# Wq and Wk loaded with their bias columns behind W1, their product moved ahead of the first convolution, and the head of a fused graph kernel reordered

## What was changed

Wq and Wk come in arrays widened by a bias column and a zero column; they are loaded directly behind W1, and the loads of the second pair go behind them. The product `mT` takes the place of the second `warm_up`, ahead of the first convolution, and its extra column gives Wk^T bq, so that four of the ten small bias products fall away. W2 is no longer scaled in a VectorE pass of its own: ScalarE scales as it copies the high part, and VectorE scales and subtracts in one instruction, a slice at a time. Instructions of the head change places on ScalarE, VectorE and GpSimd; the repeated iteration is the same.

```diff
             load_adj(pair(0))
             load_x(pair(0))
-            load_adj(pair(1))
             for dc in range(DC):
                 sp.dma_start(w1T[:, dc, :], w1[:, dc, :]).then_inc(w1_landed[dc], 16)
+            sp.dma_start(wq[:, :, :], wq_bq).then_inc(wqk_landed, 16)
+            sp.dma_start(wk[:, :, :], wk_bk).then_inc(wqk_landed, 16)
+            load_adj(pair(1))
+            sp.dma_start(b1_rows[:, :], b1.partition_broadcast(P)).then_inc(b1_landed, 16)
             load_x(pair(1))
-            sp.dma_start(b1_rows[:, :], b1.partition_broadcast(P)).then_inc(b1_landed, 16)
-            sp.dma_start(wq_nat[:, :, :], wq_w).then_inc(wqk_landed, 16)
-            sp.dma_start(wk_nat[:, :, :], wk_w).then_inc(wqk_landed, 16)
...
             def bias_products():
                 pe.wait_ge(bw2_ready, 1)
-                pe.wait_ge(bqk_landed, 32)
-                for col, w, b in ((0, wk_nat, bq_col), (2, wq_nat, bk_col)):
-                    for dc in range(DC):
-                        for oc in range(DC):
-                            pe.matmul(b_attn[:, col + dc:col + dc + 1], w[:, oc, dc * P:(dc + 1) * P], b[:, oc:oc + 1],
-                                      start=(oc == 0), stop=(oc == DC - 1))
+                for dc in range(DC):
+                    for oc in range(DC):
+                        pe.matmul(b_attn[:, dc:dc + 1], wq[:, oc, dc * P:(dc + 1) * P], wk[:, oc, D:D + 1],
+                                  start=(oc == 0), stop=(oc == DC - 1))
...
# TensorE, order of the head
             sx(pair(0), 0)
             sx(pair(0), 1)
-            warm_up(6)
+            m_transposed()
             pe.wait_ge(w1T_hi_ready, DC)
             pe.wait_ge(w1T_lo_ready, DC)
             out1(pair(0), 1)
...
             sx(pair(1), 0)
             sx(pair(1), 1)
-            m_transposed()
             beta_w2()
...
# ScalarE
             def split_mT():
                 act.wait_ge(mT_done, 1)
-                act.activation(mT_hi[:, :, :], b_val[0][:, :].rearrange("p (c d) -> p c d", c=DC),
-                               ACT.Copy).then_inc(mT_hi_ready, 1)
+                for kc in range(DC):
+                    act.activation(mT_hi[:, kc, :], b_val[kc][:, 0:D], ACT.Copy).then_inc(mT_hi_ready, 1)
+                    act.activation(wvT_hi[:, kc, D:D + 1], b_val[kc][:, D:D + 1], ACT.Copy).then_inc(mT_hi_ready, 1)
...
             relu(pair(0), 1)
+            split_mT()
+            split_sx(pair(1))
             relu(pair(0), 0)
-            split_sx(pair(1))
             split_w2g()
-            split_mT()
...
# VectorE
+            def split_w2g(hc):
+                dve.wait_ge(gamma_halved, 1)
+                dve.wait_ge(w2g_hi_ready, hc + 1)
+                dve.scalar_tensor_tensor(w2g_lo[:, hc, :], w2T[:, hc, :], gamma_half[:, hc:hc + 1],
+                                         w2g_hi[:, hc, :].bitcast(F32), ALU.mult, ALU.subtract).then_inc(w2g_lo_ready, 1)
...
             incidence(pair(0))
-            incidence(pair(1))
+            halve_gamma()
             split_w1T()
             split_sx(pair(0))
+            incidence(pair(1))
             node_weights(pair(0))
...
             first_conv(pair(0), 1)
-            scale_w2T()
...
             shift_h(pair(0))
-            split_w2g()
+            first_conv(pair(1), 1)
             halve_beta_w2()
             halve_b2()
-            first_conv(pair(1), 1)
             first_conv(pair(1), 0)
+            split_w2g(0)
+            split_w2g(1)
             statistics(pair(1), ln1, 1)
             split_sh(pair(0), 1)
+            split_w2g(2)
+            split_w2g(3)
...
             split_sx(pair(2))
+            split_mT()
             shift_h(pair(1))
+            split_wvT()
             second_conv(pair(0), 1)
-            split_mT()
...
             second_conv(pair(1), 1)
-            split_wvT()
             first_conv(pair(2), 0)
             split_x1T(pair(0))
...
# GpSimd
             first_row(pair(3))
+            beta_term_biased(pair(1))
+            residual(pair(1))
             rstd_of_x1(pair(0))
             edge_weights(pair(3))
-            beta_term_biased(pair(1))
-            residual(pair(1))
```

More of the change, by code:

```diff
@@ L68, in wait, with build @@
         eng.wait_ge(sem, value)
-def build(nc, x, adj, w1, b1, gamma, beta, w2, b2, wq_w, wq_b, wk_w, wk_b, wv_w, wv_b, out):
+def build(nc, x, adj, w1, b1, gamma, beta, w2, b2, wq_bq, wk_bk, wv_w, wv_b, out):
     PAIRS, C, _, D = x.shape
@@ L109, in build @@
         wvT = sb("wvT", [P, DC, D])
-        wq_nat = sb("wq_nat", [P, DC, D])
-        wk_nat = sb("wk_nat", [P, DC, D])
+        wq = sb("wq", [P, DC, D + 2])
+        wk = sb("wk", [P, DC, D + 2])
         b1_rows = sb("b1_rows", [P, HID])
@@ L116, in build @@
         beta_col = sb("beta_col", [P, HC])
-        bq_col = sb("bq_col", [P, DC])
-        bk_col = sb("bk_col", [P, DC])
         w1T_hi = sb("w1T_hi", [P, DC, HID], F32R)
@@ L121, in build @@
         w2T = sb("w2T", [P, HC, D])
-        w2g = sb("w2g", [P, HC, D])
+        gamma_half = sb("gamma_half", [P, HC])
         w2g_hi = sb("w2g_hi", [P, HC, D], F32R)
@@ L129, in build @@
         bw2_half = sb("bw2_half", [P, D])
-        small = sb("small", [P, 8])
-        wkb, c2_col, bqbk = small[:, 0:DC], small[:, 2:2 + DC], small[:, 4:5]
+        small = sb("small", [P, DC + 1])
+        c2_col, bqbk = small[:, 0:DC], small[:, DC:DC + 1]
         neg_half = sb("neg_half", [P, G])
@@ L207, in build @@
         b1_landed, b2_landed, bv_landed = sem("b1_landed"), sem("b2_landed"), sem("bv_landed")
-        gamma_landed, beta_landed, bqk_landed = sem("gamma_landed"), sem("beta_landed"), sem("bqk_landed")
+        gamma_landed, beta_landed = sem("gamma_landed"), sem("beta_landed")
         ident_ready, ident_zeroed, consts_set = sem("ident_ready"), sem("ident_zeroed"), sem("consts_set")
@@ L213, in build @@
             sem(n) for n in ("w1T_hi_ready", "w2g_hi_ready", "mT_hi_ready", "small_ready", "wvT_hi_ready"))
-        w1T_lo_ready, w2g_ready, w2g_lo_ready, bw2_ready, mT_lo_ready, wvT_lo_ready, b2_halved = (
-            sem(n) for n in ("w1T_lo_ready", "w2g_ready", "w2g_lo_ready", "bw2_ready", "mT_lo_ready", "wvT_lo_ready",
+        w1T_lo_ready, gamma_halved, w2g_lo_ready, bw2_ready, mT_lo_ready, wvT_lo_ready, b2_halved = (
+            sem(n) for n in ("w1T_lo_ready", "gamma_halved", "w2g_lo_ready", "bw2_ready", "mT_lo_ready", "wvT_lo_ready",
                              "b2_halved"))
@@ L327, in m_transposed @@
                     for oc in range(DC):
-                        last = pe.matmul(b_val[0][:, kc * D:(kc + 1) * D], wk_nat[:, oc, kc * P:(kc + 1) * P],
-                                         wq_nat[:, oc, :], start=(oc == 0), stop=(oc == DC - 1))
+                        last = pe.matmul(b_val[kc][:, 0:D + 2], wk[:, oc, kc * P:(kc + 1) * P], wq[:, oc, :],
+                                         start=(oc == 0), stop=(oc == DC - 1))
                 last.then_inc(mT_done, 1)
@@ L333, in bias_products @@
                 pe.wait_ge(bw2_ready, 1)
-                pe.wait_ge(bqk_landed, 32)
-                for col, w, b in ((0, wk_nat, bq_col), (2, wq_nat, bk_col)):
-                    for dc in range(DC):
-                        for oc in range(DC):
-                            pe.matmul(b_attn[:, col + dc:col + dc + 1], w[:, oc, dc * P:(dc + 1) * P], b[:, oc:oc + 1],
-                                      start=(oc == 0), stop=(oc == DC - 1))
+                for dc in range(DC):
+                    for oc in range(DC):
+                        pe.matmul(b_attn[:, dc:dc + 1], wq[:, oc, dc * P:(dc + 1) * P], wk[:, oc, D:D + 1],
+                                  start=(oc == 0), stop=(oc == DC - 1))
                 for oc in range(DC):
-                    last = pe.matmul(b_attn[:, 4:5], bq_col[:, oc:oc + 1].to_broadcast([P, P]), bk_col[:, oc:oc + 1],
+                    last = pe.matmul(b_attn[:, DC:DC + 1], wq[:, oc, D:D + 1].to_broadcast([P, P]), wk[:, oc, D:D + 1],
                                      start=(oc == 0), stop=(oc == DC - 1))
@@ L488, in _ @@
             bias_products()
-            pe.wait_ge(w2g_hi_ready, 1)
-            pe.wait_ge(w2g_lo_ready, 1)
+            pe.wait_ge(w2g_hi_ready, HC)
+            pe.wait_ge(w2g_lo_ready, HC)
             out2(pair(0), 1)
@@ L504, in _ @@
             pe.wait_ge(small_ready, 1)
[L505 to L508, removed]
+            pe.wait_ge(mT_hi_ready, 2 * DC)
+            pe.wait_ge(mT_lo_ready, 2 * DC)
+            pe.wait_ge(wvT_hi_ready, 1)
+            pe.wait_ge(wvT_lo_ready, 3)
             z_transposed(pair(0))
@@ L526, in split_w2g @@
             def split_w2g():
-                act.wait_ge(w2g_ready, HC)
-                act.activation(w2g_hi[:, :, :], w2g[:, :, :], ACT.Copy).then_inc(w2g_hi_ready, 1)
+                act.wait_ge(gamma_halved, 1)
+                act.wait_ge(w2_landed, 16)
+                for hc in range(HC):
```

(45 more changed lines are left out.)

## What the kernel has to compute

```python
# layer 0: hypergraph convolution, relu, layer norm, second convolution
h = relu(Dn * (H @ (Be * (H.T @ (x @ W1.T)))) + b1)
h = layer_norm(h) * gamma + beta
x = layernorm(x + (Dn * (H @ (Be * (H.T @ (h @ W2.T)))) + b2) + x)
# layer 1: attention over the nodes of a graph, weighted by adj
query, key, value = x @ Wq.T + bq, x @ Wk.T + bk, x @ Wv.T + bv
weight = adj * exp(query @ key.T)
x = layernorm(x + weight / weight.sum(-1) @ value)
```

## Where the time went without the edit

| | before |
|---|---|
| median of 3 runs | 475.01 us (473.38 to 476.51) |
| the profiled execution | 473.76 us, span 472.0 us |
| TensorE (PE) busy | 455.2 us, 96% |
| VectorE (DVE) busy | 368.9 us, 78% |
| GpSimd (POOL) busy | 307.5 us, 65% |
| ScalarE (ACT) busy | 282.9 us, 60% |
| granted TensorE clock | 0.993 |

### Profiler output for the unedited kernel

The page is one execution under the profiler, slowest core; times in us unless marked ns, Lnnn a source line. Parts: engine busy times, 40 slices in busy tenths (PEclk is TensorE's granted clock), DMA queues, the critical chain, the costliest instruction groups (busy, mean ns, idle before and its releaser), DMA issues. The chain is left out here.

```text
span 472.0 us, 11787 instructions
## 1 busy us (share of the span) xinstructions
PE 455.2 (96%) x3398; PEld 431.1 (91%) x3398; DVE 368.9 (78%) x1231; ACT 282.9 (60%) x584; POOL 307.5 (65%) x526
## 2 busy tenths in 40 slices
PE   8998999999999999999999999999999999999882
PEld 7898999999999999999999999999999999999871
DVE  4887888777788877788887778888777888877652
ACT  2636555667755565775556577555657655566642
POOL 3465666776766776676667666666766666777533
PEclk9999999999999999999999999999999999999997
DMA  7311022121122222112221110221221121111001
GB/s 238 143 44 47 2 68 68 67 70 38 31 68 69 67 67 67 30 36 67 67 67 67 67 34 33 67 67 67 67 67 31 36 68 58 56 35 35 23 23 45
DMA packets 20110, 27.90 MB, mean 59 GB/s; under 512 B 2544, under 2 KB 10992, under 8 KB 20080
## 3 DMA queue, kind: packets, MB, share of 16 engines
q1 hardware_dynamic: 19728, 27.53, 18.0%
q10 hardware_dynamic: 288, 0.00, 0.0%
q0 software_dynamic: 64, 0.00, 0.0%
HBM read 19.14 MB, written 8.39 MB: 58 GB/s over the span
## 5 line engine op out<-in xcount | busy, mean ns | idle before, releaser
L564 ACT ACTIVATE h_relu<-h_pre 128x512 f32<-128x512 f32 x64 | 40.4, 632 | 109.0 <-DVE h_pre L808 108.7
L307 PE MATMUL bank<-w2g_hi,sh_hi 128*128 128x256 f32 x256 | 77.4, 302 | 0.6 <-DVE sh_lo L823 0.6
L1002 POOL TENSOR_TENSOR ln_rstd<-ln_ve,neg_half 128x2 f32<-128x2 f32 x96 | 68.0, 708 | 7.6
L308 PE MATMUL bank<-w2g_lo,sh_hi 128*128 128x256 f32 x256 | 71.6, 280 | 0.0
L309 PE MATMUL bank<-w2g_hi,sh_lo 128*128 128x256 f32 x256 | 71.5, 279 | 0.0
L823 DVE TENSOR_TENSOR sh_lo<-bank,sh_hi 128x512 fp32r<-128x512 f32 x64 | 44.1, 690 | 32.5 <-ACT sh_hi L578 32.0
L1000 POOL TENSOR_TENSOR ln_ve<-ln_mv,eps_row 128x2 f32<-128x2 f32 x64 | 13.1, 204 | 77.5 <-DVE ln_mv L792 77.4
L382 PE MATMUL bank<-s_mat,h_norm 128*128 128x128 f32 x512 | 62.7, 276 | 0.6 <-ACT h_norm L571 0.6
L382 PEld LDWEIGHTS bank<-s_mat,h_norm 128*128 128x128 f32 x512 | 59.8, 192 | 0.9 <-ACT h_norm L571 0.8
L307 PE MATMUL bank<-w1T_hi,sx_hi 128*128 128x512 f32 x128 | 51.1, 400 | 0.6 <-DVE sx_lo L800 0.5
L307 PEld LDWEIGHTS bank<-w2g_hi,sh_hi 128*128 128x128 f32 x256 | 48.0, 188 | 2.9 <-issue 0.7
(11 more groups left out here) (103 smaller groups left out, 1298.5 us busy)
## 6 DMA issues: line engine op xcount, KB each, us to landing
x_in<-in_x_dram SPq DMA_DIRECT2D x32, 256.0 KB, 2.8
out_dram<-y SPq DMA_DIRECT2D x32, 256.0 KB, 2.1
adj_in<-in_adj_dram SPq DMA_DIRECT2D x32, 128.0 KB, 2.8
adjT<-in_adj_dram SPq DMA_DIRECT2D x32, 128.0 KB, 2.7
w1T<-in_L_gnn_W_dram SPq DMA_DIRECT2D x2, 256.0 KB, 4.4
w2T<-in_L_gnn_W_dram SPq DMA_DIRECT2D x1, 512.0 KB, 7.8
b_rows<-in_L_gnn_b_dram SPq DMA_DIRECT2D x1, 256.0 KB, 6.7
wq_nat<-in_L_gnn_Wq_w_dram SPq DMA_DIRECT2D x1, 256.0 KB, 5.8
```

The lines of the kernel that those rows point to most:

```text
L307: pe.matmul(psum, hi, r_hi, start=start, stop=False)
L308: pe.matmul(psum, hi, r_lo, start=False, stop=False)
L1002: pool.tensor_tensor(rstd[:, :], ve[:, :], neg_half[:, :], ALU.pow).then_inc(rstd_done, 1)
```

## Expected

TensorE, busy 96% of the span, was taken to bound the kernel, with only the head changed: gains of 4.4 us less 1.2 and 1.4 leave about 1.8 us, so 473.2 us; range 470.5 to 475.6 us.

## On the chip

The kernel now needs 0.63% more time.

The changed kernel takes 476.88 us (median of 20 runs, 475.75 to 479.86) against 474.59 us for the kernel before. The quotient of these medians is 1.0048; the ratio over the runs is 1.0063, with a 95% interval of 1.005 to 1.0077. The median is 1.3 us above the range that was given, and on the other side of "before" from the 473.2 us forecast. The profiled execution of the changed kernel took 479.40 us (span 477.6), 5.6 us of span more than the profiled one of before and 2.5 us above its own median, so the steps read from it are larger than those of the median. The mean granted TensorE clock differs from run to run: of the 20 runs 7 had 0.985 or 0.986 (median 478.46 us, the profiled one among them) and 13 had 0.988 to 0.992 (median 476.35 us).

A forecast was written before the change was run, and what follows sets the result against it.

The forecast's parts named there:

- three gains for TensorE: Head, TensorE's chain: moved product of Wq and Wk 1.9 us, dropped bias products 0.95, shorter wait before first attention product; together 4.4.
- two givebacks: Head: first convolution about 1.2 us later because its product needs Wk, and a TensorE wait of about 1.4 us through VectorE.
- Moving the product of Wq and Wk out of the stretch behind the first convolution: TensorE, head: the product leaves the stretch where it holds TensorE for 1.9 us, and stands where idle warm-up matmuls stood.
- four bias products dropped: TensorE, head: the four bias products that went took 0.95 us of its chain.
- 1.57 us wait ahead of the first attention product: TensorE, head: should shrink, as the split of Wv ahead of the transposed x1's copy moves some 8 us earlier on VectorE.
- The late start through Wk: Ahead of the first convolution: Wk lands near 9.0 us, the product ends near 10.8, the convolution starts about 1.2 us later.
- a Wk that lands as late as before: Strongest way to end slower: first convolution starts near 13.4 us, 3.8 late; head loses 0.8 us, 475.8 us; slower 0.04.
- the VectorE giveback: VectorE, head: splitting mT, perhaps 1.1 us, ahead of the shift for pair 1's normalised h makes TensorE wait about 1.4 us.
- The wait that the prediction did name: TensorE, head: about 1.4 us for pair 1's normalised h, whose shift stands behind the split of mT on VectorE.
- The part behind the head: The iteration filling the rest after the first 43 us: the same as before, so no gain is expected there.

## Review

### Why the prediction was wrong

The prediction had three gains for TensorE (4.4 us) less two givebacks (2.6 us) and forecast 473.2 us; the kernel took 476.88, 2.3 us more than before.

**The gains in TensorE's own work came nearly as forecast.** Moving the product of Wq and Wk out of the stretch behind the first convolution had pair 1's first convolution start 1.33 us earlier (16.23 for 17.56 us) although pair 0's had started 0.52 us later, so the move gave 1.85 us for the 1.9 forecast. With four bias products dropped (0.95 us forecast), the two remaining groups took 1.4 us where three had taken 2.2. The 1.57 us wait ahead of the first attention product also went, but that the moved split of Wv did it, as forecast, is not shown: with that split back at its old place the wait stayed away in two traced runs. It came back, at 1.47 us, only when GpSimd's order was put back too and VectorE's normalisation of x took 2.49 us in place of 1.41.

**The late start through Wk cost less than forecast.** It was put at 1.2 us. Wk landed at about 8.4 us (issued at 3.1, 5.3 us to landing) where 9.0 had been estimated, the product began at 8.46 us after an idle 0.49 us, and the first convolution started 0.52 us later than before. The way to a slower kernel that the prediction named, a Wk that lands as late as before, did not occur.

**The step that failed is the VectorE giveback, put at 1.4 us.** The prediction had pair 1's `sh` product wait only for the normalised h, made late by the split of mT ahead of its shift. `sh` also needs `second_conv` of pair 0, which reads the PSUM bank that `sh` overwrites, and the change puts the splits of both mT and Wv ahead of it on VectorE. It started 3.86 us later (31.33 for 27.47), and TensorE sat idle for 3.27 us where it had not stopped at all. This order is the main cause of the measured outcome: with those two splits alone put back behind `second_conv`, the kernel took 475.25 us, a ratio of 1.0013 to the kernel before (0.9992 to 1.0035) in place of 1.0063, and `sh` began 4.99 us after the first `out2` in place of 6.34.

The wait that the prediction did name was there too, but not by its mechanism. The normalised h was ready at 30.52 us, and alone would have held TensorE for about 1.9 us of the 3.27. The split of mT was not what made it late: with both splits put back it came at the same distance from pair 0's `sh` (10.10 us for 10.08), because its shift ended with GpSimd's beta term in both runs. With GpSimd's beta term and residual moved back behind its other work, in a version that had VectorE's order put back and `w2g_lo` split early, the shift took 0.16 us in place of 1.26.

**The idle stretch also cost clock, which the prediction left out.** Behind it the granted clock stood at 0.50 (1.2 GHz) until past 37 us; `sh` took 3.75 us in place of 2.05, and a 512-column matmul 0.63 in place of 0.39. To separate this from the wait, TensorE was given matmuls on zeros to fill the gap, in a version whose first wait had been removed: VectorE was about as late as without them, the clock stayed at 1.00, and 477.44 became 475.60 us. So some 1.8 us of that version's loss is clock. The Trainium skill, "TensorE: Matmul & The Clock Gate", "What's actually happening", says that the default state is throttled and activity releases it. The trace of the changed kernel agrees, with 1.00 before the idle stretch, 0.50 behind it and 1.00 again from 38 us, after TensorE had been busy from 31.95; but in the version with both splits put back and `w2g_lo` split early, an idle stretch of 2.70 us left the clock at 1.00.

**A second new wait, not forecast, swallowed the gain before that.** VectorE's new `w2g_lo` splits took 3.94 us for four, because GpSimd was working on the beta term and the residual; TensorE waited 1.79 us for the last of them. Moved to where GpSimd is idle, the four took 1.66 us. It was not the main cause: with this alone the kernel took 477.44 us, as TensorE only reached the next wait sooner (4.07 us). The Trainium skill, "SBUF — State Buffer", "Who interferes with whom", says that a VectorE instruction with two SBUF inputs contends with a GpSimd instruction that reads SBUF, and that what they contend for is an exclusive lock. The traces agree: a shift of two elements took 1.26 us and ended within 0.02 us of a GpSimd instruction of 1.26 us, and 0.16 us where GpSimd was idle, while the split of mT, from PSUM, kept its 0.42 us beside it.

**Where the expected gain went.** With both splits put back on VectorE, `w2g_lo` split early and GpSimd's order put back, but the product early and the bias products still removed, the kernel took 474.46 us, ratio 0.9996 (0.9979 to 1.0013). TensorE then came early to `sh` of pair 1 and waited 1.59 us for its mean, its rstd and its shift, and 1.47 us for x1. In the kernel before TensorE had come to that `sh` without a gap, but `second_conv` had ended only 0.65 us earlier (27.95 for 28.60 us): the chain through VectorE and GpSimd had little slack, and work taken from TensorE turned into waiting for that chain.

**The part behind the head is longer too, which the prediction put at nothing.** From `sh` of pair 2 to the end, the kernel before took 428.48 us in its trace and the changed kernel 429.23; the six edited versions took 429.07 to 429.31 us, the one at a ratio of 0.9996 included. So 0.6 to 0.8 us went with the change itself in every traced run, in iterations whose program is the same; the kernel before has one trace for this, and the cause stays open. It fits that the version with all three edits, at a mean clock of 0.992 to 0.995 in its ten runs, is 0.9 us above the 473.56 us median of the nine runs of the kernel before beside it with such a clock.

**What stays open.** Which of the two splits costs more was not separated by a run; in the trace of the changed kernel the pieces of mT hold VectorE for 0.79 us (28.05 to 28.84), Wv's with its two CASTs for 1.81 us (29.52 to 31.33). TensorE's clock fell at a wait of 1.80 us in two traced runs and not at the same wait (1.79 us) in the changed kernel's own; why was not settled.

### What to carry to other kernels

Before moving an instruction forward on an in-order engine, list everything that stands behind it in its new place and who waits for each, PSUM banks to be freed included: two splits that nobody needed for 10 us stood ahead of an instruction that the busiest engine waited for, and putting them back behind it took the kernel from 476.88 to 475.25 us. An engine that is busy all the time in a stretch need not be the only limit of it; look at how much slack the next chain has before counting removed work as time. If a wait on TensorE can't be removed, filling it with matmuls can save the clock: 1.84 us here, in a version whose clock was still up when the filling began, and nothing in one where it had already fallen.

### What the runs showed of the hardware

Two small VectorE instructions on SBUF operands were drawn out to the end of GpSimd's current instruction: 1.23 us for a CAST of two elements a partition (0.16 us for the next one, with GpSimd idle), 1.26 us for a shift of two (0.16 us with GpSimd idle). Four `w2g_lo` splits took 1.66 us with GpSimd idle and 3.94 us beside it. It went the other way too: GpSimd's residual, begun while VectorE's split of Wv was running, took 1.60 us in the changed kernel and that split its 0.68 us; with the split put back elsewhere the residual took 1.28 us.

The granted clock fell to 0.50 at idle stretches of 1.80, 3.27 and 4.07 us in four traced runs, and stayed at 1.00 at others of 1.79 and 2.70 us. Ahead of the stretches of 1.79 and 1.80 us TensorE had run 1.4 us of products one column wide.
